# Second attention of a fused transformer block: score products split by head, other shares of work on the engines

## What was changed

Key and query stacks now hold each head by itself: even heads at partitions 0 to 49, odd heads at 64 to 113, 48 rows of features and two rows for the maximum (ones in the key stack). A maximum unit is one head with both query halves, two matmuls of 256 columns, where before it was one query half of two heads, one matmul of 512 columns. Units rotate through three PSUM banks (0, 1, 5) instead of two, and run up to a batch and seven units ahead. In the order of TensorE a pair of heads is two `scores`, two `smax`, two `scores`, two `smax` matmuls in a row. The value products and the output projection are cut into halves and spread over the pairs; their results use one bank (4), copied out in two halves. The maximum rows go to the query stack by ScalarE's small copy and two DMAs instead of two ScalarE writes of 1024 elements. A stack is filled by four transfers instead of nine. The two layernorm steps `norm` of six of the batches move from VectorE to ScalarE. The last batch's query work lies within the first attention batch, whose second-to-last query is projected before it. The loops over batches are unrolled.

```diff
-AHEAD = (2, 1, 2, 2, 1, 1, 1, 1, 1, 1, 1, 1, 1, 0, 0, 0)
+LEAD = 7
+STACK = 3 * DK
+TERMS = STACK + 2
 FIRST_MAXIMA = ((0, 0), (0, 0), (0, 0), (0, 0), (0, 2), (2, 2), (2, 2), (2, 4))
-ROWS_AT = 13
-PLACE_AT = (13, 14)
-PLACED_BY = 1
+FIRST_UNITS = (2, 2, 2, 1, 2, 1, 1, 1, 1, 1, 1, 1, 2, 2, 2, 1)
+ROWS_AFTER = (6, 4)
...
+TENSOR_SIDE = (("values 2 1", "values 3 0"), ("values 3 1",), ("heads 0", "heads 1"), ("values 0 0", "values 0 1"),
+               ("values 1 0", "values 1 1"), ("turn",), ("out 0 0", "out 0 1"), ("out 1 0", "out 1 1", "values 2 0"))
+OF_THIS = ("values 0 0", "values 0 1", "values 1 0", "values 1 1", "values 2 0")
+LAST_QUERIES = {1: "turn", 2: "project 0", 3: "project 1"}
+SCALAR_SIDE = {3: ("copy 1",), 9: ("copy 0",), 11: ("turn",), 12: ("norm 0",), 13: ("norm 1",)}
+
+VECTOR_SIDE = {1: ("add 0",), 2: ("add 1", "stats 0"), 3: ("stats 1",), 5: ("aggregate", "variance"), 6: ("divide", "scale 0"),
+               7: ("scale 1",), 14: ("maximum",)}
+
+
+def units_at(b, h):
+
+    first = HEADS * (b + 1)
+    if b == 0:
+        at = first + sum(FIRST_UNITS[:h])
+        return list(range(at, at + FIRST_UNITS[h]))
+    return [first + LEAD + h] if first + LEAD + h < HEADS * B else []
+
+
+def bank_of(unit):
+
+    return (0, 1, 5)[(unit - HEADS) % 3]
...
-        KS = gu(3072, 6144, F16).rearrange("p (z u e k) -> p z u e k", z=3, u=PAIRS, e=2)
+        KS = gu(3072, 3072, F16).rearrange("p (z u k) -> p z u k", z=3, u=PAIRS)
+        MT = gu(6144, 128, F16)
...
             def load_keys(b, slot):
 
-
-                for row, part in enumerate((0, 0, 1)):
-                    for eo in range(2):
-                        src = k_dram[part].rearrange("(u e r) t -> e r u t", e=2, r=DK)[eo, :, :, ds(b * S, S)]
-                        at = 32 * row + DK * eo
-                        sp.dma_start(KS[at:at + DK, slot, :, eo, :], src).then_inc(s_(f"stack_in{slot}"), 16)
+                for e in range(2):
+                    sp.dma_start(KS[64 * e:64 * e + STACK, slot], stack(k_dram, e, b)).then_inc(s_(f"stack_in{slot}"), 16)
 
             def load_queries(b, slot):
 
-                for row, part in enumerate((0, 1, 0)):
-                    src = q_dram[part].rearrange("(u r) t -> r u t", r=2 * DK)[:, :, ds(b * S, S)]
-                    sp.dma_start(QS[32 * row:32 * row + 32, slot, :, :], src).then_inc(s_(f"stack_in{slot}"), 16)
+                for e in range(2):
+                    sp.dma_start(QS[64 * e:64 * e + STACK, slot], stack(q_dram, e, b)).then_inc(s_(f"stack_in{slot}"), 16)
+
+            def load_rows(b):
+
+                sp.wait_ge(s_("mt_sb"), b + 1)
+                for eo in range(2):
+                    row = 64 * eo + STACK
+                    sp.dma_start(QS[row:row + 2, b % 3], MT[96 + eo:128:2, :]).then_inc(s_("rows_in"), 16)
 
             def store_queries(b):
                 sp.wait_ge(s_("q_parts"), b + 1)
-                for part, buf in enumerate((KH, KL)):
-                    sp.dma_start(scr(q_dram, part)[:, ds(b, 1), 0, :], buf[:, ds(b, 1), 0, :]).then_inc(s_("q_out"), 16)
-                    sp.dma_start(scr(q_dram, part)[:, ds(b, 1), 1, :], buf[:, ds(b, 1), 1, :]).then_inc(s_("q_out"), 16)
+                for row, buf in enumerate((KH, KL, KH)):
+                    for g in range(DC):
+                        sp.dma_start(scr(q_dram, row, g)[:, :, ds(b * S, S)], buf[:, b, g]).then_inc(s_("q_out"), 16)
 
...
                 load_queries(b, b % 3)
+                load_rows(b - 1)
+            load_rows(B - 1)
...
             def maxima(b, n, at=0):
 
                 dve.wait_ge(s_("smax_ps"), HEADS * b + n + 1)
-                u, c = divmod(n, QT)
-                dve.tensor_reduce(NMX[:, c, 2 * u:2 * u + 2], bank(at + c).rearrange("p (e k) -> p e k", e=2), AX.X, ALU.max, negate=True).then_inc(s_("sm_free"), 1)
+                if n == 0 and b > 0:
+                    dve.wait_ge(s_("mn_ready"), b)
+                of = at + n % 2 if b == 0 else bank_of(HEADS * b + n)
+                dve.tensor_reduce(NMX[:, :, n], bank(of).rearrange("p (c k) -> p c k", c=QT), AX.X, ALU.max, negate=True).then_inc(s_("sm_free"), 1)
...
-            def place_max(b, slot, half_, at=6):
+            def copy_rows(b, at=7):
 
                 act.wait_ge(s_("mt_ps"), b + 1)
-                src = bank16(at)[96:128, 0:S].unsqueeze(1).broadcast_to([32, PAIRS // 2, S])
-                act.activation(QS[96:128, slot, half_ * PAIRS // 2:(half_ + 1) * PAIRS // 2], src, ACT.Copy).then_inc(s_("max_placed"), 1)
+                if b > 0:
+                    act.wait_ge(s_("rows_in"), 32 * b)
+                cp(MT[96:128, :], bank16(at)[96:128, 0:S]).then_inc(s_("mt_sb"), 1)
 
             def exps(b, u, e):
                 act.wait_ge(s_("pt_free"), PAIRS * b + u + 1)
...
             def side(b, what):
-                if what == "heads":
-                    act.wait_ge(s_("pt_free"), PAIRS * (b + 2))
-                    cp(OT[:, :].rearrange("p g q -> p (g q)"), PS[:, 4:6, :].rearrange("p e n -> p (e n)")).then_inc(s_("ot_ready"), 1)
+                if what[:4] == "copy":
+                    z = int(what[-1])
+                    act.wait_ge(s_("pt_free"), PAIRS * (b + 1) + 4 * (z + 1))
+                    cp(OT[:, 2 * z:2 * z + 2].rearrange("p g q -> p (g q)"), bank(4)).then_inc(s_("ot_ready"), 1)
...
+            def norm(b, c):
+
+                act.wait_ge(s_("a_rstd"), b + 1)
+                act.activation(H[:, 2 * b + c], X[:, 2 * b + c], ACT.Identity, bias=bnmr[:, b % 2, c:c + 1], scale=brstd[:, b % 2, c:c + 1]).then_inc(s_("an_ready"), 1)
+
...
-            def smax(b, n, slot, at=0):
-
-                u, c = divmod(n, QT)
-                pe.wait_ge(s_("sm_free"), HEADS * b + n + 1)
-                mm(bank(at + c), QS[0:96, slot, u, c * P:c * P + P], KS[0:96, slot, u].rearrange("p e k -> p (e k)"), start=True, stop=True).then_inc(s_("smax_ps"), 1)
+            def smax(b, n, at=0):
+
+                u, e = divmod(n, 2)
+                rows = slice(64 * e, 64 * e + STACK)
+                to = at + e if b == 0 else bank_of(HEADS * b + n)
+                pe.wait_ge(s_("sm_free"), HEADS * b + n + (b == 0))
+                for c in range(QT):
+                    last = mm(bank(to)[:, c * S:c * S + S], QS[rows, b % 3, u, c * P:c * P + P], KS[rows, b % 3, u], start=True, stop=True)
+                last.then_inc(s_("smax_ps"), 1)
 
...
             max_rows(0, 5)
-            def scores(b, u, e, slot):
-
+            keep_awake(2, 3)
+            project(B - 2, 0)
+            project(B - 2, 1)
+            keep_awake(2, 3)
+            def scores(b, u, e):
+
+                rows = slice(64 * e, 64 * e + TERMS)
+                if u == 0 and e == 0:
+                    pe.wait_ge(s_("rows_in"), 32 * (b + 1))
                 pe.wait_ge(s_("pt_ready"), HEADS * b + 2 * u + e + 1)
                 for k in range(QT):
-                    last = mm(bank(2 + e)[:, k * S:k * S + S], KS[:, slot, u, e, k * P:k * P + P], QS[:, slot, u], start=True, stop=True)
+                    last = mm(bank(2 + e)[:, k * S:k * S + S], KS[rows, b % 3, u, k * P:k * P + P], QS[rows, b % 3, u], start=True, stop=True)
                 last.then_inc(s_("st_ps"), 1)
...
+            def next_maxima(b, h):
+
+                for unit in units_at(b, h):
+                    ahead, n = divmod(unit, HEADS)
+                    if n == 0:
+                        pe.wait_ge(s_(f"stack_in{ahead % 3}"), 64 * (ahead // 3 + 1))
+                    smax(ahead, n)
+
+            def pbody(b):
+
+                for u in range(PAIRS):
+                    if u == 0:
+                        next_maxima(b, 0)
+                    scores(b, u, 0)
+                    if u > 0:
+                        next_maxima(b, 2 * u)
+                    scores(b, u, 1)
+                    next_maxima(b, 2 * u + 1)
+                    for what in TENSOR_SIDE[u]:
+                        if what in OF_THIS:
+                            side(b, what)
+                        elif b > 0:
+                            side(b - 1, what)
+                    if b == 0:
+                        what = LAST_QUERIES.get(u, "")
+                        if what == "turn":
+                            turn_query(B - 1)
+                        elif what:
+                            project(B - 1, int(what[-1]))
+                    if u == ROWS_AFTER[b > 0] and b + 1 < B:
+                        if b > 0:
+                            pe.wait_ge(s_("on_ready"), QT * b)
                         else:
                             pe.wait_ge(s_("q_parts"), B)
                         max_rows(b + 1)
```

More of the change, by code:

```diff
@@ L235, in build, with scr, stack @@
         ot = out.rearrange("b (q p) d -> p (b q) d", p=P)
-        def scr(dram, part):
-            return dram[part].rearrange("(g p) (b t) -> p b g t", p=P, b=B)
+        def scr(dram, row, g):
+            return dram.rearrange("(g i w r) t -> g w i r t", g=DC, w=3, r=DK)[g, row]
```

(170 more changed lines are left out.)

63 lines of the change are left out of this document (27 added, 36 removed).

## The program it belongs to

```python
def proj(x, W, b):
    y = jnp.einsum('bsd,ed->bse', x, W) + b
    return y.reshape(B, S, H, dk).transpose(0, 2, 1, 3)   # 8, 16, 256, 16
Q, K, V = proj(q, Wq, bq), proj(k, Wk, bk), proj(v, Wv, bv)
attn = jax.nn.softmax(jnp.einsum('bhqd,bhkd->bhqk', Q, K), axis=-1)
out = jnp.einsum('bhqk,bhkd->bhqd', attn, V)
out = out.transpose(0, 2, 1, 3).reshape(B, S, D)
return jnp.einsum('bsd,ed->bse', out, Wo) + bo
# then x = x + tanh(g) * that, and a layernorm opens the next block
```

## Where the time went without the edit

| | before |
|---|---|
| median of 3 executions | 469.55 us (466.75 to 470.4) |
| the profiled execution, its time | 467.4 us |
| its span | 465.5 us |
| TensorE matmuls busy | 408.7 us (88%) |
| VectorE busy | 365.1 us (78%) |
| ScalarE busy | 327.6 us (70%) |
| GpSimd busy | 139.3 us (30%) |
| mean granted TensorE clock | 0.98 |
| first and last `scores` matmul start at | 269.0 and 397.9 us |

### Its profile

How to read it: one execution, slowest core, us unless ns; L and a number is a source line. 1 busy time by engine, 2 the same in 40 slices (tenths; PEclk the granted TensorE clock), 3 DMA queues, 4 the chain that set the end, 5 groups by cost and what they waited for, 6 DMA issues and landing times.

```text
span 465.5 us, 7799 instructions
## 1 busy us (share of the span) xinstructions
PE 408.7 (88%) x2737; PEld 256.5 (55%) x2737; DVE 365.1 (78%) x754; ACT 327.6 (70%) x470; POOL 139.3 (30%) x120
## 2 busy tenths in 40 slices
PE   2999899789999929988899888999999998869974
PEld 2889688545544404456788653545655554533343
DVE  2779957756877997997878876788898883477997
ACT  4747488686658886878577568787777778429970
POOL 3111199530006777540211104300110100005626
PEclk9999999999999968989999989999999999999999
DMA  8930100603100000000044212122022000000005
GB/s 260 347 117 0 46 0 2 180 29 128 33 3 0 0 0 1 0 1 0 1 131 131 58 39 67 34 68 69 7 63 68 1 0 1 1 0 0 2 0 182
DMA packets 35072, 24.09 MB, mean 52 GB/s; under 512 B 3552, under 2 KB 34400, under 8 KB 34912
## 3 DMA queue, kind: packets, MB, share of 16 engines
q1 hardware_dynamic: 34464, 23.67, 16.7%
q10 hardware_dynamic: 576, 0.00, 0.1%
HBM read 17.37 MB, written 6.29 MB: 51 GB/s over the span
## 4 chain that ended last, share of the span: by engine, by line
PE 57%; DVE 25%; ACT 9%; issue 5%; POOL 2%; DMA 1%; DVEq 0%; SPq 0%; ACTq 0%; POOLq 0%
PE PS L1472 15%; PE PS L1617 7%; PE PS L1570 5%; PE PS L1547 5%; PE PS L1605 4%; DVE GU L801 4%; PE PS L1563 3%; PE PS L1335 3%; PE PS L1381 3%; PE PS L1363 2%; PE PS L1638 2%; DVE gmx L955 2%; PE PS L1395 1%; PE PS L1402 1%; DVE GU L948 1%
## 5 line engine op out<-in xcount | busy, mean ns | idle before, releaser
L801 DVE TENSOR_REDUCE GU<-PS 128x2 f32<-128x512 f32 x128 | 82.2, 681 | 18.0 <-PE PS L1570 16.6
L1472 PE MATMUL PS<-KQ,W 128*128 128x512 f16 x396 | 89.6, 386 | 4.4 <-ACT GU L1174 3.8
L1258 ACT ACTIVATE GU<-PS 128x512 f32<-128x512 f32 x128 | 73.5, 598 | 26.5 <-PE PS L1605 24.8
L1472 PEld LDWEIGHTS PS<-KQ,W 128*128 128x128 f16 x396 | 38.8, 99 | 51.0 <-ACT GU L1174 4.1
L371 POOL TENSOR_TENSOR brstd<-bvare,half 128x2 f32<-128x2 f32 x16 | 11.9, 746 | 160.4 <-DVE bvare L872 105.4
L1010 ACT ACTIVATE GU<-PS 128x512 f32<-128x512 f32 (+1 forms) x64 | 40.0, 657 | 22.0 <-PE PS L1472 11.6
L1570 PE MATMUL PS<-GU 96*128 96x512 f16 x128 | 45.8, 384 | 9.4 <-DVE GU L801 5.7
L1605 PE MATMUL PS<-GU 128*128 128x256 f16 x256 | 48.3, 273 | 1.8 <-ACT GU L1258 1.5
L432 POOL TENSOR_TENSOR GU<-GU 128x1024 int32<-128x1024 int32 x12 | 28.1, 2357 | 32.2 <-DVE GU L706 32.2
L1605 PEld LDWEIGHTS PS<-GU 128*128 128x128 f16 x256 | 22.6, 98 | 21.8 <-ACT GU L1258 7.5
L1547 PE MATMUL PS<-W,GU 128*128 128x256 f16 x288 | 33.1, 272 | 1.4 <-issue 1.4
(11 more groups left out here) (211 smaller groups left out, 861.3 us busy)
## 6 DMA issues: line engine op xcount, KB each, us to landing
GU<-k_scratch SPq DMA_DIRECT2D x48, 64.0 KB, 2.4
GU<-q_scratch SPq DMA_DIRECT2D x24, 128.0 KB, 2.6
k_scratch<-KQ SPq DMA_DIRECT2D x4, 512.0 KB, 5.4
q_scratch<-KQ SPq DMA_DIRECT2D x32, 64.0 KB, 1.7
out<-H SPq DMA_DIRECT2D x16, 128.0 KB, 1.8
GU<-in_ctx SPq DMA_DIRECT2D x4, 256.0 KB, 3.5
GU<-in_mask_BxS_ik SPq DMA_DIRECT2D x1, 1024.0 KB, 7.5
ui<-in_ctx SPq DMA_DIRECT2D x4, 256.0 KB, 5.9
```

The lines of the kernel that those rows point to most:

```text
L801: dve.tensor_reduce(NMX[:, c, 2 * u:2 * u + 2], bank(at + c).rearrange("p (e k) -> p e k", e=2), AX.X, ALU.max, negate=True).then_inc(s_(" ...
L1258: act.activation(PT[:, u, e].rearrange("p c q -> p (c q)"), bank(2 + e), ACT.Exp).then_inc(s_("pt_ready"), 1)
L1472: last = mm(out_, W0[:, n, wz, d * 768 + j * P:d * 768 + j * P + P], XT[xz][:, d, TW * c:TW * c + TW], start=(e == 0 and d == 0), stop=(e ...
```

## Timing with the edit

New time over old: 1.0225, so slower.

The changed kernel takes 479.17 us (478.08 to 479.7), the kernel before 468.15 us in the same comparison: a ratio of 1.0225, 95% interval 1.0177 to 1.0272, which is about 10.5 us slower (11.0 between the two medians). The profiled execution has a span of 477.2 us and a mean granted clock of 0.951, against 465.5 us and 0.98.

What follows compares the result with a forecast made beforehand. TensorE's fixed order paced the 16.0 us batch; VectorE would pace at 14.3 us. Middle batches save 10 us, last batch and end 3.5, the row transfer costs 1.5: 12 off 469.5 gives 457.5, predicted as 457 us, range 446 to 470.

Steps and rivals of the forecast that it cites:

- the gain in the attention: Second attention: savings less the cost of the maximum-row transfer were to take 12 us off 469.5 us.
- the six middle batches: Second attention: six middle batches were to save about 1.7 us each, 10 us together.
- the end: Last batch of the second attention and shorter maxima work at its end: together to save about 3.5 us.
- 6.9 us become about 3.5 to 4.5: Second attention, TensorE: scores (3.5 us a batch) and maxima matmuls (3.4) overlap on row halves, so TensorE stops pacing.
- I add 0.9 for remaining waits, 14.3 us a batch: Second attention: VectorE paces at 13.4 us a batch after losing two norms; 0.9 us of waits gives 14.3.
- the 9.6 us in 80: Second attention before the change: VectorE was said to idle 9.6 us in 80 for maxima products.
- The transfer of the maximum rows ahead of the first batch costs 1.5: Ahead of the second attention's first batch: moving the maximum rows was to add 1.5 us.
- The clock: Second attention: half-row products do not overlap, clock halves, new transfer waits; about 476 us; slower by over 1% given 0.11.
- under 12.5 us busy in 16: Second attention: ScalarE loses two 1.02 us writes, gains two norms and a small copy, stays under 12.5 us.

## Review

### Why the prediction was wrong

457 us with a range of 446 to 470 was forecast, and 479.17 us was measured, against 468.15 us for the kernel before.

**What made the kernel slower: the key stores, which the prediction gave no term.** It priced the changes inside the second attention and the transfer of the maximum rows, and took the new layout of the stacks in DRAM as free. The layout is written some 180 us earlier, ahead of the first feed-forward block. Rows of one head lie as high, high, low in groups of 16, so each store cuts the 128 partitions into eight groups of 16 rows. The six stores ran at a DMA share of 0.55 and about 160 GB/s, the four of before at 0.98 and 288 GB/s; they landed at 105.5 us, and ScalarE's next write to the tile they read from stood at 95.5 us before. That write, and behind it the whole first feed-forward block, came 10.1 us later. TensorE had stood still meanwhile, the clock had fallen from 2.4 to 1.2 GHz and stayed there to 110 us, and the block's first products ran at that clock, which cost another 1.5 us (17 products in 5.46 us, where 18 took 4.04).

Three changed kernels show this as the cause. With the keys' stores and loads alone put back, the change took 469.12 us (ratio to the kernel before 0.9999). With those stores and the loads that read their rows put into the kernel before, it took 479.0 us (1.0224, against 1.0225 for the whole change). With the same bytes in the plain order, it took 469.9 us (1.0023). So it is the order of the rows and not the bytes. It is not the issuing of the stores either: the last of the six had been issued by 99.7 us, and from 102 to 104 us the share was still 0.54. The rate for each unit of share was the same in both orders (160 GB/s at 0.55, 286 at 0.98), so the DMA engines were idle for more of the time, and not slower at their work.

The rule that bears on it is in the Trainium skill, "DMA: Bandwidth & Descriptors", section "Why a DMA increments its semaphore by 16 and not by 1": a transfer is spread over the largest number of engines, up to 16, that divides the slowest dimension of both sides. Here that dimension is 8 in DRAM against 128 before, so by the rule 8 engines of 16 carry it, which is an estimate of a share of 0.5 at most from these stores. The trace agrees roughly, with 0.55 against 0.98, but the engines are not told apart in the traces, so their number is not shown.

**What ate the gain in the attention: it was forecast at 12 us and came out as nothing measurable.** With the keys put back the kernel was level with before. In the trace of the whole change the six middle batches together took 93.4 us instead of 96.3, so they saved 2.9 us and not 10. The last batch, from its first to its last exponential, took 11.4 us instead of 12.4, and the stretch from the last scores product to the second feed-forward block 19.9 instead of 19.3, so the end saved 0.4 us and not 3.5. Four steps of the prediction share this.

- *"6.9 us become about 3.5 to 4.5"*, the overlap of products on different row halves. The mechanism was right where both kinds were ready: eight products took 0.55 us of the chain of waits instead of 0.88. The size was off. In a stretch where all was at its best (batches of 14.4 us), the two kinds still held 5.9 us of a chain of 16.3 us, 5.2 us a batch (5.9 times 14.4 over 16.3). In that chain pairs of scores products and pairs of maxima products often still run one behind the other; waits for free banks are the likely reason, which no run isolated. And the other products became dearer: four output products between the half-row ones took 1.06 us, where eight took 1.73 before. The Trainium skill, "TensorEngine Tiling (Array Packing)", "Key Properties", says that changing the tiling mode drains the array; the trace fits that with 0.2 us more for each such group of four, though no run isolated it.
- *"I add 0.9 for remaining waits, 14.3 us a batch"*, which took VectorE for the pace. The undisturbed batch took 15.1 us, as TensorE stood 1.1 to 1.4 us in such a batch before the transposes of the maxima, which were placed right behind the last maxima product while VectorE still had banks to reduce. This wait was missed though it can be read from the diff. With keys and queries put back, the kernel was level with before (0.9995); with the transposes one pair of heads later as well, a batch took 14.4 us and the kernel 461.51 us (ratio to before 0.9874, interval 0.9812 to 0.9935). So the estimate of the pace was fair, and the place of one wait kept it out of reach. A small misreading goes with it: of the 9.6 us in 80 that VectorE idled before its maxima steps, 8.6 was for maxima products.
- *"The transfer of the maximum rows ahead of the first batch costs 1.5"*. The way from the last down product to the first scores product grew from 7.1 to 9.0 us, so 1.9. To the first exponential it grew by only 0.6 (8.9 to 9.5 us), as a table load of 1.28 us on ScalarE, which before stood between the two, was now done ahead of the scores. The first batch, for which the prediction had no term, grew from 18.8 to 20.4 us: VectorE's queue there holds 23 maxima units and two query steps, and TensorE waits for it.
- *The clock.* The prediction named as the strongest way to a slower kernel that the half-row products do not overlap and that the clock falls, and put it at about 476 us. The products did overlap. The clock did fall, from 2.4 to 1.2 GHz, for about 20 us in all within the second attention against 3.4 before, each time behind a stretch in which TensorE had waited on VectorE or on the transfer of the rows. From the third batch on, batches with a low stretch took 16.2 to 16.6 us in three traces, not 15.1. That the waits brought the clock down is the order of events in the traces, and only the run with the waits filled by idle work speaks for it: its later batches were clean, but the total hardly moved (466.97 us). That 476 us lies near the measured time is luck, as the loss came from the key stores.

Two norms cost ScalarE 0.62 us each, against 0.41 on VectorE. ScalarE stayed under 12.5 us busy in 16, as forecast. The step that failed is thus the list of terms itself: the sum held only the stage that the change was about, and the layout that this stage reads, which it put at nothing, cost 10.1 us and 1.5 us more in clock where it is written. Inside the attention the overlap was sized too large and the waits too small, so that little was left to set against this.

### What to carry to other kernels

When a change alters how data lie in DRAM, price the writing side too: find when the last store must have landed (who next writes the buffer it reads from), and compare that with the DMA share and rate that the new shape gets. The row order can matter more than the bytes: 3.15 MB in plain order ended about 1 us ahead of the deadline, and in groups of 16 rows the same bytes missed it by 8 us in the same kernel, and by 10 us in the changed one. And in an engine with a fixed order, a step that needs another engine's last result belongs a few steps behind it: moving one pair of transposes by one pair of heads was worth about 1.2% here, a part of it in the clock.

### What the runs showed of the hardware that was not expected

- The same 3.15 MB from the same 128 partitions went at 286 GB/s into rows in plain order and at 160 GB/s into rows grouped by 16, with the share of DMA time at 0.98 and 0.55. The queue also took longer to issue them: six stores held it for 16.4 us in the grouped order and 8.0 us in the plain one.
- Products with 48 and 50 rows on the two halves of the array ran two at a time, as the chain of waits has them: 0.55 us for eight of 256 columns.
- A wait was paid for twice: while TensorE waited for the key stores the clock fell to 1.2 GHz, and behind the wait it stayed there for 3.3 us of products, at a cost of 1.5 us.
- A filler is no safe cure for the clock: eight products of 512 columns put in to keep it up ran at 1.2 GHz themselves, 0.44 us each, and stood with their whole 3.53 us ahead of the transposes that they were to bridge the wait for.
